# Another fixed order of chain steps on each engine, and another plan of PSUM banks, in a two-layer sequence kernel on eight cores

## The edit

The five strings of `ORDER` and the string `BANKS` are replaced. Every string keeps its length and its number of each letter, so each engine issues the same chain steps, each chain in its own order; what changes is how the chains are interleaved on PE, ACT, DVE, POOL and SP, and which bank each result takes. Nothing else in the file is touched. The table loads are not steps of a chain: they follow from the order of ScalarE.

```diff
--- before.py
+++ after.py
@@ -139,30 +139,30 @@
 
 
 ORDER = {
-    "PE": ("AAAAAAAAABBBBBBBBBHHHHAHHHHAAAAAAAAHHHBHHHHBBBHHHHHHBBHBBHBHHHHHHHHHHAHHHHHHLHHLLHHHHAAHLAALHAAAALHH"
-           "HBHHHBBBBBBBRHBRLLLLHHRHRHHRHHHLRHHLLHHHHHRRRRHHHHHHHHRAHHHRRHHHHHHLHLLLHHLHHLHHLLHHHBAAAAAAAABBBBBB"
-           "BBLRLRRRLHHLHRHHRHHHHHRRHHLHHHHHHLLHHRRRRHTHHTHHHHHHHRHHHRHRHHHHHHLHLLHHHHHTLTLTTHHLTTRLRRTTLLLHRHTH"
-           "HRHHHHRTHHHHHHHHLHHHRRRLLHRHHHHHHHHRHHHHRRHHHHHHTTHHHHHHHTTTTHHHTHHHHTTHHHHTHHHHHHHHHHHHHHHHTHHHHHHH"
+    "PE": ("BAAAAAAAAABBBBBBBBHHAHHHHHHAAAAAAAAHBHHHHHHHHHHHHHBBBHHHHHHBBHHHHBBBHHHHLAHLHHLHHHHHHAAAAHLALHHALAAH"
+           "HHHBHBLLRBBBRLBBBBHLHHHHHRRHLRHHHRHLHLHHHHHRRRRHHHHHHHAHHHHHHRHHHRLHLRHHLLLHLHHHLLHHHAABAAAAAABBBBBB"
+           "LBBLRLRLRHHHRRHRHHHHHRRHHHHLHHHHLHHLHHRHRRHRHHHHHHHRHHHHHHRHHHRHHHTHTLHLLHHHTTLHLTLTTTRRRLLTTLLRHRHT"
+           "HHHRHHHTHHHLHHHHHRRRHLHRHHHHHHHRLHHHHHHHHHRRHHHHHHHHHHTTHTTTTHHTHHHHHTTHHHHHHHHHTHHHHHHHHHHTHHHHHHHH"
            "HHHHHHHHHHHHHHHHHHHHHHHHHHH"),
-    "ACT": ("AWWWWAWBAAWWABAWAWABBWWBABAWBAABWHWHHWAHHBHHABABBAWAWHBHWWHHABAWHHWWBWHHWHAABWAHHAHBHHLWHHWAHHBHLHBH"
-            "LBHBHHBLBAALHAAHAALRBHHBHHAABRBBLRLLBLLLLBLHLHBRLBLLRHHLLLHHLLLRLHHHHAARBRRHRRBRRRRRHRHHRHRRARLHRRRR"
-            "HHHHHHLLHHLLHHHBAALARABBAABBLLBRAALBLALRLHLLHRHLLHHRLHHLHHLLLHHRLLLBLBHBHRRRHRHRRRRRHRHRHHHHRRRRHRHL"
-            "RRHRHHHLHHTTLHHTLHTTLTTTTTRLRLLRTTLLLLLLHRLHHTLRHLHHTHHHLRHHLLLRRRRRLRLLLHRHRRRRHRHHRRRHRRRRHHHHHHTT"
-            "HHTTTTTTTTHHHTTHHHHHHHHTHHHHTHHHHHHHHHHHHHHHH"),
-    "DVE": ("WAWWWWAWBWWBAAWAWAAAAAWWBBWBBBBABHBHWAHWWWHBWAAWBHWWHAAAAAWHAWWHWWLLWLHHLBBAHLWHWHABBBHBLBLBLLLHLLLL"
-            "LLLLHLBLLRLRARLHARAARBAAAHALHRRRRRBRRRRLBLBRRBBBBRLBRLLLHLLLLLRLLHLRRRLLRHLLRLLLLLHLLLLHLRRRRRBRRRLR"
-            "RRLHLRLRALHRLLHARRLRRRRRHRRRRRRHRHLLLLLLLLLLLLLHLHLLLLLLRRRRLRBLRRRAAAAAAABALLBRLRLRRRRRRRRRRLRHLLLH"
-            "RLHLLHLLRRRHRBRLBBRLRHBBRBLLLLHLLRRLRRHRLRRRLRRHRHRRHLLLRLLLRLHRRLRRRHRRRRRHRLRLHLLLTLTLLLLLLLHTLTTT"
-            "RRLRLLRLRTLTTTTTTRRRRRRLLRRTTRRRRLRLLLLLTLTHTTTRTTTTTTTTTHTHLRLRHRHLLRHHRLHHLRRRRRLRRRLRLLHRRLRLLHLH"
-            "LLHLRLHHRRRRRRHRRHRHRRHRHRHTTHTTTTHTTTHHTTTTTHTTHTHHTTTHTHTTTTHTTTTTTTTHTHHHHHHHHHHHHHHHHHTTTT"),
-    "POOL": ("ABAAAHHHBBBHHHHHAALHAHHHHHBHBBLHLRHHAHBRHRHHHABHBAHLHHHHHLHHLRAAHHRHHRHBBHHHHHLHHHHHHTLTTTRLTHRHHRHH"
-             "HHHHHHHTTTTHTHTHHHHHHHHHHHHHHT"),
-    "SP": ("AWWWRBWWLAWWBWAWWWBWWWLALBLRRLLRRRLLLLLRRRRRLLRRLLRRTT"),
+    "ACT": ("BAWWBWWAWWAAWWAAAAWBBWWABABWBAAWBHWAHHHHWHBBAAHBBAAAWHHWBHHWWHHWHHAHBWAAHAHHWWHBAWLHWHHWWHBLBHABLHHH"
+            "HHBABHHLBLBBAAAHLRHBAALHLLBRHBRBBALLHLBLLHHLLLHRLBLHLARLHHBLLBLRHHHHAHRRBLRABRRRHHRRRHRHRHAHHRLHRRRH"
+            "RLHHRRLHLHLHRHHABLAAARAABBLLBBALALRLLALBRBLHLHRHLRHLHHHHHLLHLHLRBBLLHHLBLHHRHRRRRRRRRHHHRRRRHHHRRHLR"
+            "RHHHRHRHLHHHTTHLTLTLTTTTTTRLRRLLTTLLLLRHLRHTHLLHHLLTLHRLHLLHHRRRHRRRLHLRRHHRRRRHHRLRLRHHHHRRRRHHHHTT"
+            "TTTTTTTTHHHHHTTHHHHHHHTHHHTHHHHHHHHHHHHHHHHHH"),
+    "DVE": ("WBAWWWWAWWBWWAAAAAAAAWWBWBBBABWHBBHBAWWWHWBAHAAWAHAWHAAHBWHWAWLLLHWWHHLWLWHAWHWWLBLLLBLLBLAHBHLLBBBB"
+            "LLHLLLRRRLLLRALBLRBHAAALARRRLRAHARARRRRRLBLLBHLLLLBHLRRRLLBLBBBBRLLLHRRRHLRLRLLLLHHLLRLLRLLARRLLHLRR"
+            "LLRHRRRLRHLRRALRHHRRRRBLLLRHLLRLLLLLLLLRRRRLRHHLRLLLRLRRRLRLRRBLRRAARAAAAAALLLBBLRRLRRRLRRRRLRRLRRHL"
+            "LRLLHHBBBRHRRRBRLBHBHRRLLRLLLLLLLHLHLRRRRRRRRRRHRLRLRLLHLRLLHRHLRRRHRRHRRRRRRLHLRLHTTLLLLLLLLLLTLTRR"
+            "RLLTRTLRLTLTTTTRRRRRTRTRRRRRLRTRTLLLLRLLTTLTTHLTTTHTRTTTTTTLTRRLHLLRRHHLLHHRRRRRHRRRHLRRRRHHLLHLLRLH"
+            "LLLLRHHLHHLRRRRRRRHRRRRHRHTTTTTTHHTTTHHHTTTTTTTTHHHHTTTTTTHTTHHTTTTTTTTTHHHHHHHHHHHHHHHHHHTTTT"),
+    "POOL": ("BAAAAHHBHBBHHHHHALHAAHHHHHHHBLBRBLHHHHRAHRHBHHBAAHLHHBHHHLHHLRAAHRHHHRHBHBHHHHLHHHHHHLTTRTLTTRHHRHHH"
+             "HHHHHHTTTTHTHHTHHHHHHHHHHHHHHT"),
+    "SP": ("WBAWWWWWWAWLBWWWRAWWBWLLLLRRRRRBALLLLLRLRRRLLRRRLLRRTT"),
 }
-BANKS = ("2345672345672345672345675623756423642342342753427563427563275374632574632525327465327453267435267345"
-         "2673452673452673452673452675234675235467246372472472472472634572634257625376256526452645226246452643"
-         "7264357264357264572645726457236457236457236457425734265734267356437526437526437526437526437264375264"
-         "37526437526437526437526")
+BANKS = ("2345672345672345672345675234652374652365235232325357462354623673567573423424565732465732645732645736"
+         "4257364257364257364532674254236754263754752647526752727534627534627354263542635274635274563274536527"
+         "4362754362754367543653476253476253476253476254762543762543762543765243764364352764352764325764325764"
+         "32576432576432576432576")
 
 
 class Signal:
```

## What the kernel has to compute

```python
x = LN(x + attn0(x))   # q,k,v = rms(x) W; w = exp(rms k); y = sigmoid(rms q) * cumsum(w v)/cumsum(w)
                       # u,g = split(y W_swiglu); u * silu(g) @ W_out          (hidden width 1024)
x = LN(x + ffn0(x))    # base matrix, shared low-rank part, top 2 of 6 low-rank experts (rank 16)
x = LN(x + attn1(x))   # 512 channels: 4-tap causal conv, silu, dt = softplus(..), a scan
                       # s = exp(dt A) s + dt B X; (C s + D X) * sigmoid(gate) @ W_out
x = LN(x + ffn1(x))    # shared SwiGLU (352) and top 2 of 8 SwiGLU experts (176 each)
```

## Where the time went without the edit

| | before |
|---|---|
| median of three runs | 410.11 us |
| the profiled execution, time / span of its slowest core | 408.87 / 406.9 us |
| granted TensorE clock, mean, of the eight cores | 0.953 to 0.961 |
| TensorE (PE) busy | 337.6 us, 83% |
| VectorE (DVE) busy | 306.4 us, 75% |
| ScalarE (ACT) busy | 291.4 us, 72% |
| GpSimd (POOL) busy | 120.3 us, 30% |

### One profiled run, no edit

One profiled execution on the slowest core, in us unless ns is written; L12 is line 12 of the kernel. 1 busy time (PEld: TensorE's weight loads), 2 busy tenths in 40 slices (PEclk: granted clock), 3 DMA queues, 4 the chain that ended last, 5 costly groups with the idle time before them and its releaser, 6 DMA issues.

```text
span 406.9 us, 6983 instructions; the slowest of 8 cores (403.6 to 406.9 us)
## 1 busy us (share of the span) xinstructions
PE 337.6 (83%) x2448; PEld 233.7 (57%) x2448; DVE 306.4 (75%) x802; ACT 291.4 (72%) x536; POOL 120.3 (30%) x160
## 2 busy tenths in 40 slices
PE   1865988788999889989999995966986999999975
PEld 0643766576566447556786662543854655557862
DVE  3598479686769678994589998896876886986643
ACT  3688899999789987654378867758653868764442
POOL 1005232524331337231511333120171040125223
PEclk9995999999999998999999997998997899999989
DMA  7980484120140011020042003001002001000100
GB/s 166 332 278 5 116 247 172 56 53 1 27 92 14 0 28 51 1 53 0 2 67 64 2 1 79 0 1 27 0 2 53 2 0 27 1 2 0 41 2 14
DMA packets 24426, 21.15 MB, mean 52 GB/s; under 512 B 17816, under 2 KB 22680, under 8 KB 23880
## 3 DMA queue, kind: packets, MB, share of 16 engines
q1 hardware_dynamic: 24392, 20.72, 19.4%
HBM read 15.99 MB, written 0.52 MB: 41 GB/s over the span
## 4 chain that ended last, share of the span: by engine, by line
PE 39%; ACT 28%; DVE 15%; issue 9%; POOL 5%; DMA 2%; SPq 1%; ACTq 0%; POOLq 0%; DVEq 0%
PE bank L682 12%; PE bank L684 10%; PE bank L683 10%; ACT L939 10%; ACT hTh L1040 3%; ACT sg L1031 2%; POOL hTl L1588 2%; PE bank L739 2%; ACT Wh L947 2%; DMA X<-in_wpack_dram 2%; ACT X L1099 2%; DVE X L1429 1%; ACT pj L1126 1%; DVE kqv L1362 1%; POOL yTl L1579 1%
## 5 line engine op out<-in xcount | busy, mean ns | idle before, releaser
L1588 POOL TENSOR_TENSOR hTl<-sg,hTh 128x256 f16<-128x256 f32 (+5 forms) x76 | 62.2, 819 | 185.5 <-ACT hTh L1040 185.4
L939 ACT ACT_TABLE_LOAD x60 | 77.0, 1283 | 14.8 <-PE bank L684 5.8
L682 PE MATMUL bank<-yTh,Wh 128*128 128x256 f16 (+1 forms) x192 | 61.4, 320 | 18.0 <-POOL yTl L1579 7.8
L683 PE MATMUL bank<-yTl,Wh 128*128 128x256 f16 (+1 forms) x192 | 61.4, 320 | 0.0
L684 PE MATMUL bank<-yTh,Wl 128*128 128x256 f16 (+1 forms) x192 | 61.4, 320 | 0.0
L1382 DVE SCALAR_TENSOR_TENSOR sg<-bank,sg 128x256 f32<-128x256 f32 (+5 forms) x76 | 35.9, 473 | 32.3 <-PE bank L684 21.0
L682 PE MATMUL bank<-Wh,hTh 128*128 128x256 f16 (+1 forms) x184 | 51.0, 277 | 6.5 <-POOL hTl L1588 3.7
L1031 ACT ACTIVATE sg<-bank 128x256 f32<-128x256 f32 (+5 forms) x76 | 32.4, 428 | 30.6 <-PE bank L684 23.6
L683 PE MATMUL bank<-Wl,hTh 128*128 128x256 f16 (+1 forms) x184 | 50.7, 276 | 0.0
L684 PE MATMUL bank<-Wh,hTl 128*128 128x256 f16 (+1 forms) x184 | 50.7, 275 | 0.0
L1429 DVE SCALAR_TENSOR_TENSOR X<-pj,sm,X 128x256 f32<-128x256 f32 (+1 forms) x72 | 45.6, 646 | 4.6 <-ACT X L1099 3.8
(11 more groups left out here) (178 smaller groups left out, 827.4 us busy)
## 6 DMA issues: line engine op xcount, KB each, us to landing
xa<-in_x_dram SPq DMA_DIRECT2D x8, 256.0 KB, 4.3
drive<-in_wpack_dram SPq DMA_DIRECT2D x2, 1024.0 KB, 11.1
tok<-in_x_dram SPq DMA_DIRECT2D x4, 256.0 KB, 5.8
mine_y<-in_wpack_dram SPq DMA_DIRECT2D x1, 1024.0 KB, 12.9
pj<-in_wpack_dram SPq DMA_DIRECT2D x1, 1024.0 KB, 16.0
tok<-in_x_dram SPq DMA_DIRECT2D x2, 512.0 KB, 4.6
X<-in_wpack_dram SPq DMA_DIRECT2D x1, 1014.0 KB, 17.5
pj<-in_wpack_dram SPq DMA_DIRECT2D x1, 896.0 KB, 6.2
```

What stands on the lines that cost most here:

```text
L682: pe.matmul(dst, lhs[0], rhs[0], start=first, stop=False, skip_group_check=True)
L683: pe.matmul(dst, lhs[0], rhs[1], start=False, stop=False, skip_group_check=True)
L939: act.preload_act_table_set(functions)
L1588: pool.tensor_tensor(hTl[0:m, n % HR, 0:cols], sg_of(which, u, i)[0][0:m], hTh[0:m, n % HR, 0:cols], ALU.subtract).then_inc(h_lo, 1)
```

## Timing with the edit

The edit saved 6.3% of the run time.

The new kernel takes 383.83 us (median of four runs, 382.96 to 385.65) against 409.69 us for the old one on the same chip: a ratio of 0.937, with a 95% interval of 0.931 to 0.943. The profiled execution took 383.54 us, and its slowest core again is core 3, with a span of 381.5 us. In some executions part of the cores run at a lower granted clock and take longer, so the kernels of the experiments are compared by the median span of the cores whose mean granted clock was above 0.93: 405.4 us for the old kernel (168 spans, 402.5 to 409.3), 378.8 us for the new one (32 spans, 375.4 to 383.6), 26.6 us less.

The account below looks back on a forecast made before the run. The prediction took the bound to differ by stretch: ScalarE from 40 to 160 us, PE nearly full for long stretches elsewhere. Its sum was 410.1 - 8 - 3 = about 399 us, range 389 to 408 us.

Parts of the forecast that it names:

- ScalarE bounds the stretch from 40 to 160 us: From 40 to 160 us: ScalarE busy 38.40, 36.30, 36.73 of each 40 us; fewer table loads would shorten its time.
- The count of loads: ScalarE's table loads up to chain H's 65th step, about 42 against 26: about 20.5 us saved, 10.3 where it is fullest.
- 8 us of the 16.6 us of idle time: From 40 to 160 us: PE idles 16.6 us, partly waiting for silu results; 8 us of it taken back.
- the first 40 us: Start of the kernel: hangs on loading and splitting weights and a 7.3 us wait for GpSimd; no gain taken.
- The stretch from 240 to 280 us: Late stretch with PE busy 28.84 of 40 us: may give 3 us more as chains arrive in better step.
- TensorE's busy time was held fixed: Whole kernel: every instruction stays, only order and banks change; the sum has no term for PE's busy time.
- The way to a slower kernel: At PE's waits and bank claims: forty waits of 0.5 us, 20 us, giving 419 us; slower by over 1%: chance 0.07.

## Afterwards

### Why the prediction had the direction and missed the size

The prediction was 399 us, 389 to 408; the new kernel took 383.8 us against 409.7. The main cause is the interleaving of all engines together: it takes 18 us out of TensorE's idle time (69.3 to 51.2 us in the slowest core's profile), and the same matrix instructions take another 7 us less (337.6 to 330.3 us busy), at a mean granted clock of 0.976 for 0.953. It happens in two places of about the same worth. Up to the 909th matrix instruction the time fell from 165.5 to 152.4 us. There ScalarE is the fullest engine from 40 us on, and the new order has 20 function table loads for 32; with 12 loads put back this part took 165.0 us again. But the loads are not the whole of it: with ScalarE's order alone changed, and 22 loads there, it took 163.6 us. In the rest the new interleaving is faster without saving loads: with the new order there alone, and two loads more than before, the kernel's median core span fell from 405.4 to 392.1 us.

**ScalarE bounds the stretch from 40 to 160 us, and its table loads can be saved.** Right, and it was the more useful reading of the profile: the engine was busy 36 to 38 us of each 40 while TensorE was idle for 16.6 us in all. The chain of work that ended last spent 26% of the time from 40 to 160 us in table loads, and in the new kernel 6% of the time from 40 to 152.4 us. Twelve loads of 1.283 us put back into the new order there cost 17 us.

**The count of loads: 16 against 8 at chain H's 28th step, 42 against 26 at its 65th, no large change behind it.** The first pair is right. The second is 38 against 26 when the strings are counted out, so 12 loads are saved there and not 16. Behind it the new order has 24 loads for the old one's 22. The traces have 60 and 50, so 12.8 us of ScalarE's time were saved and not 20.5.

**8 us of the 16.6 us of idle time come back in the early stretch.** The size is about right: from 40 us to the 909th instruction the idle time fell from 16.6 to 8.2 us. That was luck in part, since half was taken without a number behind it, and the waits for silu results that were named for it are mostly elsewhere: of their 8.2 us in the old kernel 2.3 lie between 40 and 160 us. The part up to the 909th instruction is 13.1 us shorter all the same, as TensorE also lost 2 us of idle time in the first 40 us, where the prediction took nothing, and 2.7 us of busy time. The one 7.3 us wait for GpSimd there did stay (5.8 us).

**"The stretch from 240 to 280 us ... may give 3 more as the chains arrive in better step."** This is the step that failed: the late term was mis-sized. The part behind the 909th instruction is 12.3 us shorter, 7.6 of idle and 4.7 of busy time, four times the 3 us that were given, and 4.9 of the 12.3 us lie in its last 80 us, where the prediction had nothing. It does not come from what went before: with the old order up to there and the new one behind, this part takes 229.8 us, beside 229.1 in the new kernel and 241.4 in the old. The prediction priced what it could count, table switches, and gave the rest of the strings, which it could not read, next to nothing. With silu and tanh replaced by copies, so that no switch is left in either kernel, the new order is still 16.6 us faster (373.0 against 389.6 us). Seen so, the loads make 10 us of the 26.6, the other interleaving 16.6; seen from the new kernel, where 12 loads put back cost 17.8 us, the loads make more. The two gains hang together, and no one split is the right one.

**TensorE's busy time was held fixed.** The profile of before showed the price: in 240 to 280 us the granted clock was 0.87, so part of the stretch ran at 1.2 GHz and not at 2.4. TensorE had been busy for 0.83 us of the three from 246 to 249 us, and from 249 to 255 us the granted clock was 0.55 and 0.50. The clock over the second part went from 0.95 to 0.98. This term, 7.3 us, was missing from the sum. The Trainium skill, in "TensorE: Matmul & The Clock Gate", Part 1, says that the array's clock is gated by how busy TensorE has recently been. The traces of the two kernels agree in direction, 7.3 us of busy time beside 18.1 of idle time. The sum of idle time does not fix the amount: with the new order early and the old one late, the late part had 34.7 us of idle time for the old kernel's 33.0, and its clock was 0.92 for 0.95.

**The way to a slower kernel: steps standing behind late ones, or bad bank claims.** It did not happen here, but it is real: with ScalarE's order alone changed (56 loads for 60) the median span was 411.4 us, 6.0 us more than before, although a replay of the measured durations through the kernel's waits had promised 10 us less. Over the old order bank claims did not matter: another plan of banks gave a ratio of 1.001, 0.996 to 1.007.

What stays open: which of the late part's waits the new order removed. TensorE's waits at claims for ScalarE's silu, 8.2 us before, are all but gone, but no run took them away alone. Which engine's string made the gain is open as well: of single strings only a new one for ScalarE was run, and the others were changed together, early or late. The new kernel's own bank plan was not run apart from its order.

### What to carry to other kernels

When engines run fixed interleavings, price a new order by equal work, not by equal time: find an instruction count that both kernels have reached, and compare the parts on either side. Count table switches in the stretch where ScalarE is the fullest engine: in the new order 12 of them there cost more than their own time. But do not take the count for the gain, since ten fewer in the old order of the other engines gained next to nothing, and a reordering can relieve later waits that no count shows. Give idle time that TensorE loses a second price, the clock that it may get back; and do not reorder one engine against the others' old order on the word of a replay.

### What the runs showed of the hardware

A switch of function table cost its load and little beside it. This is from the chain that ended last in the old kernel, with start and length in us:

```profile
248.82 0.63 ACT kqv L1006
249.47 1.28 ACT L939
250.76 0.39 ACT sg L1031
```

The load starts 0.02 us after the exp ends and the silu starts 0.01 us after the load. Without a load between them two such instructions overlap a little: in the same trace the one that starts at 248.23 us and takes 0.70 us is still running when the next starts at 248.80. So a switch delays ScalarE by about 1.4 us in all, an estimate from these rows. The Trainium skill, in "ScalarE: Activation LUTs", section "What ACT_TABLE_LOAD costs", gives 1283 ns for the load, which the traces have to the nanosecond, and about 1380 ns of drain on top for every switch to a different set, of which this trace shows no more than the 0.1 us or so just told; the measurement decides. A load of the set that is already loaded, written a second time, does not reach the chip: of 62 written loads 50 ran.

What a load costs the end is not its length. The 59 that were left out of the old order gave back 15.8 us, 0.27 us each; the 12 that were added to the new order early cost 17.8 us, 1.5 us each.

The granted clock fell to its lower level, 1.2 GHz, after TensorE had stood. These are three stretches of the old kernel; from 252 to 255 us TensorE was busy all the time, at half the clock:

```profile
246.00:249.00 3.00, 0.83 (x6) 0.50 (x6) 2.96 (x6) 3.00 (x6) 0.00 (x0) 1.00 0.84 162
249.00:252.00 3.00, 0.80 (x2) 0.28 (x3) 2.13 (x6) 2.94 (x5) 1.54 (x2) 0.55 0.40 92
252.00:255.00 3.00, 3.00 (x8) 1.06 (x7) 1.85 (x3) 0.93 (x2) 2.42 (x2) 0.50 0.02 5
```
